# A coupling network's later cycles: order, PSUM banks, and one product made by GpSimd

**Trace summary.** One profiled execution on the slowest core, in us unless ns is written; L12 is line 12 of the kernel. 1 busy time (PEld: TensorE's weight loads), 2 busy tenths in 40 slices (PEclk: granted clock), 3 DMA queues, 4 the chain that ended last, 5 costly groups with the idle time before them and its releaser, 6 DMA issues.

```text
span 3297.4 us, 34394 instructions; the slowest of 8 cores (3264.3 to 3297.4 us)
## 1 busy us (share of the span) xinstructions
PE 2420.4 (73%) x11480; PEld 1011.5 (31%) x11480; DVE 1568.5 (48%) x2383; ACT 1301.7 (39%) x1823; POOL 88.5 (3%) x129
## 2 busy tenths in 40 slices
PE   4877516778450678725999995796867885899998
PEld 1332202334120233212444442332312221344443
DVE  3534753113654543583675562664323211756754
ACT  2335413654000334512353241455546783523521
POOL 0000000000111000000000000000000000000000
PEclk8998858889775889866999997898989998899999
DMA  6000374775566410125011006422130024310100
GB/s 136 26 26 1 102 180 101 218 224 182 159 195 186 93 52 1 51 107 174 1 52 51 8 19 113 58 37 57 23 67 1 10 41 107 119 52 1 52 26 26
DMA packets 153805, 258.43 MB, mean 78 GB/s; under 512 B 41379, under 2 KB 68131, under 8 KB 153636
## 3 DMA queue, kind: packets, MB, share of 16 engines
q1 hardware_dynamic: 93268, 194.36, 18.8%
q0 software_dynamic: 60368, 61.87, 10.5%
HBM read 234.19 MB, written 58.72 MB: 89 GB/s over the span
## 4 chain that ended last, share of the span: by engine, by line
PE 54%; DMA 16%; DVE 12%; ACT 10%; issue 6%; SPq 1%; DVEq 0%; ACTq 0%; POOLq 0%; POOL 0%
PE pbig L1779 14%; PE pb L1795 8%; PE pbig L1795 5%; ACT a1P L1532 5%; PE pb L477 4%; PE pb L1384 4%; PE pbig L461 3%; PE pbig L464 3%; PE pb L1474 2%; DMA wfcq_d<-qout 2%; DMA xs_a<-a1xr 2%; PE pb L1426 2%; DMA a0xt<-xs_a 2%; DMA wprq_d<-qout 2%; DMA cn<-cn_w 2%
## 5 line engine op out<-in xcount | busy, mean ns | idle before, releaser
L1779 PE MATMUL pbig<-lnx,wfcq 128*128 128x512 bf16 x2048 | 447.3, 381 | 8.4 <-DVE lnx L1891 8.4
L1532 ACT ACTIVATE a1P<-pbig,a1neg 128x1024 bf16<-128x1024 f32 (+1 forms) x320 | 309.3, 982 | 206.7 <-PE pbig L1454 202.5
L1795 PE MATMUL pb<-gs,wprq 128*128 128x512 bf16 x1280 | 280.2, 379 | 0.0
L1779 PEld LDWEIGHTS pbig<-lnx,wfcq 128*128 128x128 fp8e4 x2048 | 201.1, 98 | 253.2 <-issue 14.2
L477 PE MATMUL pb<-f0h1b,cn 128*128 128x512 bf16 x768 | 209.7, 429 | 44.4 <-ACT f0h1b L588 36.1
L1847 ACT ACTIVATE g<-pbig 128x512 bf16<-128x512 f32 x256 | 151.9, 596 | 150.1 <-PE pbig L1779 150.0
L1474 PE MATMUL pb<-a1P,a1v 128*64 128x512 bf16 (+3 forms) x640 | 124.2, 376 | 114.6 <-ACT a1P L1532 51.6
L1924 DVE TENSOR_TENSOR accq<-accq,gsq 128x1024 f32<-128x1024 f32 x120 | 146.8, 1224 | 56.3 <-ACT gsq L1834 56.0
L1795 PEld LDWEIGHTS pb<-gs,wprq 128*128 128x128 fp8e4 x1280 | 125.2, 98 | 153.7 <-issue 4.6
L461 PE MATMUL pbig<-xn,cn 128*128 128x512 bf16 x512 | 128.4, 396 | 57.0 <-DVE xn L708 34.3
L1795 PE MATMUL pbig<-gs,wprq 128*128 128x512 bf16 x768 | 169.7, 379 | 0.0
(11 more groups left out here) (259 smaller groups left out, 3591.1 us busy)
## 6 DMA issues: line engine op xcount, KB each, us to landing
qst<-wfcT SPq DMA_DIRECT2D x64, 512.0 KB, 5.5
qst<-wprT SPq DMA_DIRECT2D x64, 512.0 KB, 4.5
xs_a<-f0fx SPq DMA_DIRECT2D x8, 2048.0 KB, 7.0
xt<-xs_a SPq DMA_DIRECT2D x8, 2048.0 KB, 8.9
f0fx<-xT SPq DMA_DIRECT2D x4, 2048.0 KB, 10.6
a0xt<-xs_a SPq DMA_DIRECT2D x4, 2048.0 KB, 20.5
a0xr<-xs_a POOLq DMA_DIRECT2D x4, 2048.0 KB, 11.0
xs_b<-a0xr POOLq DMA_DIRECT2D x4, 2048.0 KB, 11.3
```

What stands on the lines that cost most here:

```text
L1532: S.activation(sb[f"a1P{i % 4}"][:, :, o:GRP], src, AF.Exp, bias=sb["a1neg"][:, t % 2, p:p + 1], scale=0.125).then_inc(*s["a1exp"].up(i))
L1779: i = T.matmul(fcb[m % 3], sb["wfcq"][:, c, m * 128:(m + 1) * 128], lnx[:, c, :], start=(c == 0), stop=(c == 7))
L1795: i = T.matmul(prb[m % 3], sb["wprq"][:, c, m * 128:(m + 1) * 128], sb["gs"][:, c, :], start=(c == 0), stop=(c == 31))
```

**Timings so far.**

| | before |
|---|---|
| time, median of 3 runs | 3301.39 us |
| the profiled execution | 3298.96 us |
| span of the slowest core in it (core 3) | 3297.4 us |
| TensorE matmul busy | 2420.4 us (73%) |
| VectorE busy | 1568.5 us (48%) |
| ScalarE busy | 1301.7 us (39%) |
| GpSimd busy | 88.5 us (3%) |
| mean granted TensorE clock, core 3 | 0.882 |

**Computes.**

```python
def _L0_ffn_ref(x, ...):
    gf = _global_net(x.mean(axis=1, keepdims=True), ...)
    out = x
    for _ in range(3):
        tf = _coupling_net(out, ...)          # 1024 -> 1024 -> 512 -> 256 -> 1, gelu between
        combined = 0.7 * gf + 0.3 * tf
        coupling = 0.1 + adaptive_range * (combined - 0.5) * 2.0
        out = out + coupling * _twist(out)    # o_r, o_i, p_r, p_i -> p_r, -p_i, -o_r, o_i
    return out
# used as: x = x + 0.5 * _L0_ffn_ref(_layernorm(x), ...)
```

**Patch.** Four things change, all in the coupling network; the arithmetic stays. (1) From step 3 on, when u and v are complete, each of the four second-layer results and both third-layer results get a PSUM bank of their own (`f0_bank`); in steps 0 to 2 they share banks as before. (2) The matmuls of the first second-layer result wait for the gelus in pairs of chunks instead of for all eight, in every step. (3) From step 3 on the orders change: TensorE puts the third layer of step `i - 1` behind the second result of step `i` instead of the first, ScalarE interleaves the two gelus of the third layer with those of the first layer, and VectorE starts the mix of step `i + 1` first and puts the row of step `i - 2` (before: `i - 1`, behind the whole mix) in its middle. (4) In the third cycle (steps 8 to 11) GpSimd makes the product a u, alternating between two buffers `f0tmp` and `f0tmp2`; VectorE makes b v and adds the two.

```diff
@@ -278,6 +278,7 @@
         at("f0gh2", [128, 2], BF16, off=o + 1216)
         at("f0s", [128, 16], F32, off=o + 1248)
         at("f0tmp", [128, 2, GRP], BF16, off=o + 2048)
+        at("f0tmp2", [128, 2, GRP], BF16, off=r1 + 96 * K)
         at("v_tm", [128, 16, D], BF16, off=r1 + 32 * K)
         at("a0wv", [128, NCH, D], BF16, off=r1 + 32 * K)
         at("a0wo", [128, NCH, D], BF16, off=r1 + 48 * K)
@@ -401,6 +402,19 @@
         V.wait_ge(s["f0w_cn1"].sem, s["f0w_cn1"].at(call))
         V.tensor_scalar(sb["cn1n"], sb["cn1"][:, 2:6, :], -1.0, None, ALU.mult).then_inc(*s["f0wrep"].up(call, "neg"))
 
+    def pool_f0_mix(self, call, i, k):
+
+        s, G, sb = self.s, self.G, self.sb
+        if k == 0:
+            G.wait_ge(s["f0b"].sem, s["f0b"].at(call, i, "a"))
+            if i == 8:
+                G.wait_ge(s["f0uv"].sem, s["f0uv"].at(call, 3, 7))
+                G.wait_ge(s["f0u"].sem, s["f0u"].at(call, 3, 7))
+        if i > 8 or k >= 2:
+            G.wait_ge(s["f0pre"].sem, s["f0pre"].at(*((call, i, k - 2) if k >= 2 else (call, i - 1, k + 2))))
+        a2 = sb["f0a"].unsqueeze(1).to_broadcast([128, 2, GRP])
+        G.tensor_tensor(sb[("f0tmp", "f0tmp2")[k % 2]], sb[f"f0U{i % 4}"][:, 2 * k:2 * k + 2, :], a2, ALU.mult).then_inc(*s["f0pt"].up(call, i, k))
+
     def f0_src(self, call):
         return self.d["xT"] if call == "a" else self.d["xs_b"]
 
@@ -464,16 +478,31 @@
             i = T.matmul(v, w, xn[:, (c + 4) % 8, :], start=(c == 0), stop=(c == 7))
         i.then_inc(*s["f0uv"].up(call, t, m))
 
+    def f0_bank(self, i, name, m):
+
+        if i < 3:
+            return self.pb[4 + m % 2] if name == "h2" else self.pb[6]
+        if name == "h2":
+            return self.pb[4 + m] if m < 2 else self.pbig[:, (m - 2) * 512:(m - 1) * 512]
+        return self.pbig[:, 1024:1536] if m else self.pb[6]
+
     def pe_f0_h2(self, call, i, m):
         s, T, sb = self.s, self.T, self.sb
-        ps = self.pb[4 + m % 2]
-        if m == 0:
-            T.wait_ge(s["f0h1"].sem, s["f0h1"].at(call, i, 7))
-            if i == 0:
-                T.wait_ge(s["f0w_cn2"].sem, s["f0w_cn2"].at(call))
-        if i or m >= 2:
-            T.wait_ge(s["f0h2"].sem, s["f0h2"].at(*((call, i, m - 2) if m >= 2 else (call, i - 1, 2 + m))))
+        ps = self.f0_bank(i, "h2", m)
+        if i == 0 and m == 0:
+            T.wait_ge(s["f0w_cn2"].sem, s["f0w_cn2"].at(call))
+        if i < 3 and m >= 2:
+            T.wait_ge(s["f0h2"].sem, s["f0h2"].at(call, i, m - 2))
+        elif i > 3:
+            T.wait_ge(s["f0h2"].sem, s["f0h2"].at(call, i - 1, m))
+        elif i and m < 2:
+            T.wait_ge(s["f0h2"].sem, s["f0h2"].at(call, i - 1, 2 + m))
+        elif i == 3:
+            T.wait_ge(s["f0u"].sem, s["f0u"].at(call, 3, 7))
+            T.wait_ge(s["f0v"].sem, s["f0v"].at(call, 3, 7))
         for c in range(NCH):
+            if m == 0 and c % 2 == 0:
+                T.wait_ge(s["f0h1"].sem, s["f0h1"].at(call, i, c + 1))
             j = T.matmul(ps, sb["cn2"][:, c, m * 128:(m + 1) * 128], sb[f"f0h1b{i % 2}"][:, c, :], start=(c == 0), stop=(c == 7))
         j.then_inc(*s["f0h2mm"].up(call, i, m))
 
@@ -484,10 +513,14 @@
             T.wait_ge(s["f0w_cn3"].sem, s["f0w_cn3"].at(call))
             T.wait_ge(s["lx_var"].sem, s["lx_var"].at(call, 3))
         for m in range(2):
-            if i or m:
+            if i > 3:
+                T.wait_ge(s["f0h3"].sem, s["f0h3"].at(call, i - 1, m))
+            elif i == 3 and m:
+                T.wait_ge(s["f0v"].sem, s["f0v"].at(call, 3, 7))
+            elif i or m:
                 T.wait_ge(s["f0h3"].sem, s["f0h3"].at(*((call, i, 0) if m else (call, i - 1, 1))))
             for c in range(4):
-                j = T.matmul(self.pb[6], sb["cn3"][:, c, m * 128:(m + 1) * 128], sb[f"f0h2b{i % 2}"][:, c, :], start=(c == 0), stop=(c == 3))
+                j = T.matmul(self.f0_bank(i, "h3", m), sb["cn3"][:, c, m * 128:(m + 1) * 128], sb[f"f0h2b{i % 2}"][:, c, :], start=(c == 0), stop=(c == 3))
             j.then_inc(*s["f0h3mm"].up(call, i, m))
 
     def pe_f0_z(self, call, i):
@@ -542,9 +575,11 @@
                     if i == 2 and m in (0, 1):
                         self.pe_f0_gc(call, 2 + m)
             self.pe_f0_h2(call, i, 0)
-            if i:
+            if 0 < i < 3:
                 self.pe_f0_h3(call, i - 1)
             self.pe_f0_h2(call, i, 1)
+            if i >= 3:
+                self.pe_f0_h3(call, i - 1)
             self.pe_f0_h2(call, i, 2)
             if i:
                 self.pe_f0_z(call, i - 1)
@@ -593,17 +628,17 @@
         if m == 0 and i >= 2:
             S.wait_ge(s["f0h3mm"].sem, s["f0h3mm"].at(call, i - 2, 1))
         S.wait_ge(s["f0h2mm"].sem, s["f0h2mm"].at(call, i, m))
-        S.activation(sb[f"f0h2b{i % 2}"][:, m, :], self.pb[4 + m % 2], AF.Gelu, bias=sb["bias_cn2"][:, m:m + 1]).then_inc(*s["f0h2"].up(call, i, m))
-
-    def act_f0_h3(self, call, i):
+        S.activation(sb[f"f0h2b{i % 2}"][:, m, :], self.f0_bank(i, "h2", m), AF.Gelu, bias=sb["bias_cn2"][:, m:m + 1]).then_inc(*s["f0h2"].up(call, i, m))
+
+    def act_f0_h3(self, call, i, m):
         s, S, sb = self.s, self.S, self.sb
-        if i:
-            S.wait_ge(s["f0zmm"].sem, s["f0zmm"].at(call, i - 1))
-        else:
-            S.wait_ge(s["lx_n"].sem, s["lx_n"].at(call, 3, 3))
-        for m in range(2):
-            S.wait_ge(s["f0h3mm"].sem, s["f0h3mm"].at(call, i, m))
-            S.activation(sb["f0h3b"][:, m, :], self.pb[6], AF.Gelu, bias=sb["bias_cn3"][:, m:m + 1]).then_inc(*s["f0h3"].up(call, i, m))
+        if m == 0:
+            if i:
+                S.wait_ge(s["f0zmm"].sem, s["f0zmm"].at(call, i - 1))
+            else:
+                S.wait_ge(s["lx_n"].sem, s["lx_n"].at(call, 3, 3))
+        S.wait_ge(s["f0h3mm"].sem, s["f0h3mm"].at(call, i, m))
+        S.activation(sb["f0h3b"][:, m, :], self.f0_bank(i, "h3", m), AF.Gelu, bias=sb["bias_cn3"][:, m:m + 1]).then_inc(*s["f0h3"].up(call, i, m))
 
     def act_f0_th(self, call, i):
         s, S, sb = self.s, self.S, self.sb
@@ -639,41 +674,51 @@
                 self.act_f0_xsq(call, 1)
             if m == 4:
                 self.act_f0_xinv(call, 1)
-        for i in range(12):
-            if i < 3:
-                for m in range(4):
-                    if i == 2 and m in (0, 1, 2):
-                        self.act_f0_gc(call, m + 1)
-                    self.act_f0_uv(call, i + 1, m)
-                    if m == 0 and i < 2:
-                        self.act_f0_xsq(call, i + 2)
-            elif i < 11:
+        for i in range(3):
+            for m in range(4):
+                if i == 2 and m in (0, 1, 2):
+                    self.act_f0_gc(call, m + 1)
+                self.act_f0_uv(call, i + 1, m)
+                if m == 0 and i < 2:
+                    self.act_f0_xsq(call, i + 2)
+            self.act_f0_h2(call, i, 0)
+            if i < 2:
+                self.act_f0_xinv(call, i + 2)
+            if i:
+                self.act_f0_h3(call, i - 1, 0)
+                self.act_f0_h3(call, i - 1, 1)
+            self.act_f0_h2(call, i, 1)
+            self.act_f0_h2(call, i, 2)
+            if i:
+                self.act_f0_th(call, i - 1)
+            self.act_f0_h2(call, i, 3)
+            for m in range(4, NCH):
+                self.act_f0_uv(call, i + 1, m)
+        for i in range(3, 12):
+            more = i < 11
+            if more:
                 self.act_f0_h1(call, i + 1, 0)
                 self.act_f0_h1(call, i + 1, 1)
             self.act_f0_h2(call, i, 0)
-            if i < 2:
-                self.act_f0_xinv(call, i + 2)
-            if 3 <= i < 11:
+            if more:
                 self.act_f0_h1(call, i + 1, 2)
                 self.act_f0_h1(call, i + 1, 3)
-            if i:
-                self.act_f0_h3(call, i - 1)
             self.act_f0_h2(call, i, 1)
-            if 3 <= i < 11:
+            if more:
                 self.act_f0_h1(call, i + 1, 4)
+            self.act_f0_h3(call, i - 1, 0)
+            if more:
+                self.act_f0_h1(call, i + 1, 5)
+            self.act_f0_h3(call, i - 1, 1)
+            if more:
+                self.act_f0_h1(call, i + 1, 6)
             self.act_f0_h2(call, i, 2)
-            if 3 <= i < 11:
-                self.act_f0_h1(call, i + 1, 5)
-            if i:
-                self.act_f0_th(call, i - 1)
+            if more:
+                self.act_f0_h1(call, i + 1, 7)
+            self.act_f0_th(call, i - 1)
             self.act_f0_h2(call, i, 3)
-            if 3 <= i < 11:
-                self.act_f0_h1(call, i + 1, 6)
-                self.act_f0_h1(call, i + 1, 7)
-            if i < 3:
-                for m in range(4, NCH):
-                    self.act_f0_uv(call, i + 1, m)
-        self.act_f0_h3(call, 11)
+        self.act_f0_h3(call, 11, 0)
+        self.act_f0_h3(call, 11, 1)
         self.act_f0_th(call, 11)
 
 
@@ -757,34 +802,36 @@
```

(125 more changed lines are left out.)

**Outcome.** The kernel now needs 1.7% less time.

The kernel became faster: 3246.7 us (median of 4 runs, 3244.2 to 3251.2) against 3301.4 us of the kernel before on the same chips (median of 3, 3296.5 to 3311.1). The ratio is 0.983, with a 95% interval of 0.980 to 0.986. In the profiled executions the slowest core's span went from 3297.4 to 3249.6 us. Some runs, of the kernel before too, were disturbed by a lower granted clock on some of the cores; every time and ratio here leaves them out.

The account below looks back on a forecast made before the run. The prediction took the loop through VectorE, ScalarE and TensorE, not any engine, to bound cycles two and three. Cycle two's 18 us plus cycle three's 6 to 26, likeliest near 28 per call, twice, make 56 us: 3245 us, range 3208 to 3275.

Parts of the forecast that it names:

- the loop, not an engine, bounded cycles two and three: Coupling network: VectorE's next mix stands behind a row waiting for tanh; stages take 16.4 us in cycle two, 18.5 in three.
- a stage of cycle two falls to 12 us: Cycle two of the coupling network: four stages each fall by 4.4 us to 12 with gaps, 18 us less per call.
- a floor of 10.7 us: ScalarE, the busiest engine in a stage of cycle two: 15 instructions at 0.71 us each stay.
- the 9.1 us: TensorE in a stage of cycle two: 42 matmuls at the spacing 1.74 / 8 us.
- the product and VectorE's work take turns, with 70%: Cycle three: GpSimd products and VectorE's two-input work alternate at 2 to 3 us each, stage about 17 us; chance 70%.
- cycle three gives 6 to 26 us per call: Cycle three: 6 us less per call if engines take turns, 26 if GpSimd's products take 0.68 us and stages reach 12.
- the sum of 28 us per call: Cycles two and three together: likeliest gain near 28 us per call, within 18 + 6 to 18 + 26.
- The other side: Cycle three: GpSimd's product takes over 5 us, stages become chains of 24 us, whole near 3310 us; slower by over 2%: 0.04.

**Why the prediction was right, and where its terms were off.**

The prediction gave 3245 us and 3208 to 3275; measured were 3246.7. The main cause of the outcome: the new order and banks take about 85 us off (with the product left on VectorE the kernel took 3219.3 us, a ratio of 0.974), and moving the product to GpSimd gives 29 of them back, because VectorE's operations are held up while GpSimd's product runs. The move alone, on the kernel before, made it 30 us slower. How close 3245 came is luck: two terms were off in opposite directions.

**That the loop, not an engine, bounded cycles two and three: right.** The prediction said that the next mix stands behind a row (the step that turns a tanh into the next a and b) that waits for that tanh, and that the change lets the row lag one group more. With the product on VectorE and the old order of rows alone put back, a stage of cycle two went from 10 to 13.2 us and the whole up by 49 us. The row's lag alone on the kernel before took 34 us off, the other orders and the banks without it 36, both together 85, so each needs the other for its full worth. The banks carry 31 of the 85 us when they alone are taken away. The wait for gelus in pairs and the new orders on TensorE and ScalarE were not tried alone.

**That a stage of cycle two falls to 12 us: too little.** It fell to 10.0. The prediction put a floor of 10.7 us under it, 15 ScalarE instructions at their recorded 0.71; in a row of them the next starts after 0.6 to 0.65 us (two take 1.33), so recorded lengths overlap and the floor was too high. In the middle of cycle two the chain of waits stays on TensorE, with a stage every 9.48 us, near the 9.1 us that the prediction had for its 42 matmuls. Cycle two gave 25.5 and 20.7 us per call instead of 18; the second call gave less because its stages took 15.2 us before, not the 16.4 of the first call, which the prediction took for both.

**That the product and VectorE's work take turns, with 70%: right, and shown.** The stage of cycle three was put at about 17 us and came to 16.1 and 16.3. With products on GpSimd whose results VectorE never reads, four VectorE operations a stage still went from 0.55 or 0.69 to 2.3 to 2.6 us, and the kernel rose by 59 us over the one without them. The stage adds up: with the change four operations take 2.23, 2.49, 2.50 and 2.30 us, 6.9 more than alone, the four products gone from VectorE save 4 x 0.61 = 2.4, and the difference of 4.5 is what the stage is longer than with the product on VectorE (16.14 against 11.65 us). The Trainium skill, page "SBUF — State Buffer", section "Who interferes with whom", says that a VectorE instruction with two inputs in SBUF contends with a GpSimd instruction that reads SBUF, and calls this contention an exclusive lock; the trace agrees, with 2.23 and 2.49 us for operations of 0.69. The page "GPSIMD Engine Reference" of the Trainium skill, section "3.1 Elementwise — side-by-side cycle accounting", gives 4497 ns for an fp32 add of 2048 elements; half of that, 2.2 us, is an estimate for 1024, and the trace has 2.11 to 2.57 for a bf16 product.

**That cycle three gives 6 to 26 us per call: too much.** It gave 1.6 and 2.5. Its three even stages gave 2.2 to 2.4 us each, more than the 1.5 that stages of 17 us imply, but the stretch from the first mix of step 11 to the final, which the prediction counted as a fourth such stage, grew from 18.4 and 19.6 to 23.9 us. With the product left on VectorE it is 18.8 us, so 5 us of it are GpSimd's: operations held up stand in it too. The lag, which brings the row of step 8 into it beside that of step 9, costs 3.5 us there (15.3 with the old order of rows), about what the other orders and the banks save. So the sum of 28 us per call, measured 27.1 and 23.1, came out through two errors that offset each other.

**What the prediction did not ask** is what a stage of cycle three would cost with the product left where it was: 11.7 us. It set the stage after the move, 17 us, against the old one of 18.5, and so booked a gain of the new order as one of the move.

**The other side**, a GpSimd product of over 5 us, did not come: none took over 2.57 us in the change.

**What to carry to other kernels.**

When a loop runs through several engines and none is full, letting one dependency lag a step can be worth tens of us with no piece made shorter (34 us here by itself); floors are then the spacing of instructions in a dense row, not their recorded length. Work moved to GpSimd beside a busy VectorE can cost VectorE its own waiting: here each product of 2.3 us on GpSimd held VectorE up by about 1.7 us and saved it 0.6. When a change has two parts, price each against the kernel that has the other.

**What was not expected of the hardware.**

Not only operations with two tensors were shut out. The row's first operation, a `tensor_scalar` on one f32 tensor of 128x512 with two scalars per partition, took 2.30 us beside a product (2302 to 2306 ns in four cases) and 0.55 us in the kernel with the product on VectorE (545 to 549 ns in five). With GpSimd's products VectorE came to 94% busy in cycle three with 43 instructions in 48.50 us, without them to 93% with 71 in 45.80, so a busy share can hold time in which an engine only waits. And TensorE's granted clock in cycle three, 0.84 with the change (a mean of the levels of 1.2 and 2.4 GHz), was 1.00 with the product on VectorE (2.4 GHz throughout), where TensorE was busy 36.90 of 45.80 us instead of 31.29 of 48.50. What the clock itself is worth there was not measured.
